# First normalisation as two whole-chunk products, eps and negation on GpSimd, a ninth column in the top eight

**Profile.** The page is one execution under the profiler, slowest core; times in us unless marked ns, Lnnn a source line. Parts: engine busy times, 40 slices in busy tenths (PEclk is TensorE's granted clock), DMA queues, the critical chain, the costliest instruction groups (busy, mean ns, idle before and its releaser), DMA issues.

```text
span 364.3 us, 6276 instructions
## 1 busy us (share of the span) xinstructions
PE 330.8 (91%) x1623; PEld 251.5 (69%) x1623; DVE 311.0 (85%) x872; ACT 214.9 (59%) x452; POOL 222.1 (61%) x226
## 2 busy tenths in 40 slices
PE   8778868888668999999999999999999999999993
PEld 4567657776555667777777777777777777777661
DVE  3776799997796579999999999999999999999564
ACT  1355877666757756565665656565656656565441
POOL 3122366554474568685868777686858687877440
PEclk9999999999969999999999999999999999999998
DMA  4470000000001689192939476674939393855034
GB/s 130 129 186 0 3 1 14 17 1 18 14 16 30 149 162 211 34 216 57 213 76 184 102 150 136 116 169 83 196 56 226 80 198 77 175 113 117 0 104 130
DMA packets 24598, 37.26 MB, mean 102 GB/s; under 512 B 9968, under 2 KB 20352, under 8 KB 21248
## 3 DMA queue, kind: packets, MB, share of 16 engines
q1 hardware_dynamic: 24576, 37.00, 46.4%
HBM read 33.82 MB, written 3.17 MB: 102 GB/s over the span
## 4 chain that ended last, share of the span: by engine, by line
POOL 37%; issue 24%; PE 14%; ACT 11%; DVE 8%; DMA 3%; POOLq 1%; SPq 0%; ACTq 0%; DVEq 0%
POOL weighted L483 29%; ACT xn L521 3%; POOL wd_lo L493 2%; POOL gu_lo L491 2%; DVE hidden L1054 2%; ACT hid_hi L599 2%; ACT probs L548 2%; PE bank L805 2%; PE bank L763 2%; POOL gu_lo L489 2%; PE bank L689 1%; DMA ga_all<-ga_dram 1%; POOL rstd L420 1%; DMA x_all<-x 1%; PE bank L709 1%
## 5 line engine op out<-in xcount | busy, mean ns | idle before, releaser
L483 POOL TENSOR_TENSOR weighted<-silu,comb_b 128x512 f32<-128x512 f32 x104 | 135.4, 1302 | 58.9 <-ACT silu L584 58.7
L584 ACT ACTIVATE silu<-bank 128x512 f32<-128x512 f32 x112 | 67.0, 598 | 46.3 <-PE bank L787 45.9
L785 PE MATMUL bank<-h_hi,gu_lo 128*128 128x512 f32 x224 | 93.4, 417 | 0.3 <-issue 0.2
L1059 DVE TENSOR_TENSOR hid_lo<-hidden,hid_hi 128x512 fp32r<-128x512 f32 x98 | 81.6, 833 | 11.0 <-ACT hid_hi L599 3.2
L786 PE MATMUL bank<-h_lo,gu_hi 128*128 128x512 f32 x224 | 88.7, 396 | 0.0
L787 PE MATMUL bank<-h_hi,gu_hi 128*128 128x512 f32 x224 | 88.6, 395 | 0.0
L599 ACT CAST hid_hi<-hidden 128x512 fp32r<-128x512 f32 x98 | 61.0, 622 | 46.1 <-DVE hidden L1054 45.7
L1054 DVE TENSOR_TENSOR hidden<-bank,weighted 128x512 f32<-128x512 f32 x104 | 70.6, 679 | 6.9 <-POOL weighted L483 6.7
L1066 DVE TENSOR_TENSOR acc<-bank,acc 128x512 f32<-128x512 f32 x106 | 71.5, 675 | 0.1
L785 PEld LDWEIGHTS bank<-h_hi,gu_lo 128*128 128x128 f32 x224 | 42.2, 188 | 24.5 <-DVE hidden L1054 12.9
L787 PEld LDWEIGHTS bank<-h_hi,gu_hi 128*128 128x128 f32 x224 | 42.2, 188 | 10.2
(11 more groups left out here) (168 smaller groups left out, 484.4 us busy)
## 6 DMA issues: line engine op xcount, KB each, us to landing
comb_b<-comb_dram SPq DMA_DIRECT2D x52, 512.0 KB, 6.9
x_all<-x SPq DMA_DIRECT2D x8, 256.0 KB, 6.7
out<-y SPq DMA_DIRECT2D x8, 256.0 KB, 2.3
gu_raw<-w_gu SPq DMA_DIRECT2D x28, 64.0 KB, 4.0
comb_dram<-combT SPq DMA_DIRECT2D x8, 128.0 KB, 2.3
wd_raw<-w_down SPq DMA_DIRECT2D x26, 32.0 KB, 3.2
ga_all<-ga_dram SPq DMA_DIRECT2D x1, 768.0 KB, 6.3
wmod_sb<-wmod SPq DMA_DIRECT2D x1, 384.0 KB, 3.4
```

The source lines that it names most:

```text
L483: nc.gpsimd.tensor_tensor(weighted[c % 2][:], silu[c % 2][:], comb_b[u][:, chunk_cols(c)], ALU.mult).then_inc(weighted_done, 1)
L584: nc.scalar.activation(silu[c % 2][:], gate_ps[c % 2][:], ACT.Silu).then_inc(silu_done, 1)
L785: nc.tensor.matmul(dst[:], gu_lo[u][:, half, :], hi, start=True, stop=False)
L1059: v.tensor_tensor(hid_lo[c % 2][:], hidden[c % 2][:], hid_hi[c % 2][:], ALU.subtract).then_inc(low_done, 1)
```

**Starting point.**

| | before |
|---|---|
| median of 3 runs (lowest to highest) | 368.44 us (365.36 to 370.01) |
| the profiled execution, its span | 366.13 us, 364.3 us |
| TensorE busy | 330.8 us (91%) |
| VectorE busy | 311.0 us (85%) |
| ScalarE busy | 214.9 us (59%) |
| GpSimd busy | 222.1 us (61%) |
| VectorE busy, 40 to 60 us and 60 to 80 us | 19.21 and 18.93 of 20 us |
| VectorE busy, 80 to 100 us | 15.82 of 20 us |
| TensorE busy, 40 to 60 us and 60 to 80 us | 15.14 and 16.98 of 20 us |

**Reference program.**

```python
def _layernorm(x, axis=-1, eps=1e-05):
    m = jnp.mean(x, axis=axis, keepdims=True)
    v = jnp.var(x, axis=axis, keepdims=True)
    return (x - m) / jnp.sqrt(v + eps)

h = _layernorm(x, axis=-1) * (1 + ca) + sa
x = x + ga * _L0_attn_ref(h, Wk, Wq, Wv)
h = _layernorm(x, axis=-1) * (1 + cb) + sb
x = x + gb * _L0_ffn_ref(h, ...)
# in the router of the second part:
topk_w, topk_i = lax.top_k(masked_scores, K)                      # K = 6 of 64
topk_w = topk_w / (topk_w.sum(axis=-1, keepdims=True) + 1e-08)
```

**Patch.** The rows of the first normalisation are made by two products of a whole chunk (512 columns) instead of four instructions of 128 columns: a subtraction of the mean, which doesn't wait for the reciprocal deviation, and a multiplication. The addition of eps, in both normalisations, and the negation of the mean, in the second, go from VectorE to GpSimd. The router's 1e-8 becomes a constant ninth column of `top`, which the sum over the six largest takes in, so that one of the router's steps goes.

```diff
-ROUTE_STEPS = 10
+ROUTE_STEPS = 9
...
-        top = sb("top", [P, TPC, 8])
+        top = sb("top", [P, TPC, 9])
...
             def deviation(k, c):
 
-                pool.wait_ge(var_done[k], c + 1)
+                pool.wait_ge(mean_done[k], c + 1)
+                if k == 1:
+                    nc.gpsimd.tensor_scalar(neg_mean[:], mv[1][:, :, 0], -1.0, None, ALU.mult)
+                    wait(pool, xn_done[1], c)
+                link(nc.gpsimd.tensor_scalar(veps[k][:], mv[k][:, :, 1], EPS, None, ALU.add))
                 nc.gpsimd.tensor_tensor(rstd[k][:], veps[k][:], half_neg[:], ALU.pow).then_inc(rstd_done[k], 1)
...
+            v.memset(top[:, :, 8:], 1e-8)
...
             def mean_variance(k, c):
                 dve.wait_ge(stats_done[k], c + 1)
+                if k == 1:
+                    wait(dve, shift_done, c)
...
-            def variance_eps(k, c):
-                dve.wait_ge(mean_done[k], c + 1)
-                if k == 1:
-                    wait(dve, xn_done[1], c)
-                if k == 1:
-                    v.tensor_scalar(neg_mean[:], mv[1][:, :, 0], -1.0, None, ALU.mult)
-                v.tensor_scalar(veps[k][:], mv[k][:, :, 1], EPS, None, ALU.add).then_inc(var_done[k], 1)
-
             def normalised_rows(c):
 
+                dve.wait_ge(mean_done[0], c + 1)
+                wait(dve, xnT_done[0], c)
+                v.tensor_tensor(xn[0][:], x_all[:, tiles(c), :], mv[0][:, :, 0:1].broadcast_to([P, TPC, D]),
+                                ALU.subtract).then_inc(centred, 1)
                 dve.wait_ge(rstd_done[0], c + 1)
-                wait(dve, xnT_done[0], c)
-                for t in range(TPC):
-                    ins = v.tensor_scalar(xn[0][:, t, :], x_all[:, TPC * c + t, :], mv[0][:, t, 0:1],
-                                          rstd[0][:, t:t + 1], ALU.subtract, ALU.mult)
-                ins.then_inc(xn_done[0], 1)
+                dve.wait_ge(centred, c + 1)
+                v.tensor_tensor(xn[0][:], xn[0][:], rstd[0][:].unsqueeze(2).broadcast_to([P, TPC, D]),
+                                ALU.mult).then_inc(xn_done[0], 1)
...
                 elif step == 8:
                     ins = v.tensor_reduce(wsum[:], top[:, :, 8 - TOPK:], AX_X, ALU.add)
-                elif step == 9:
-                    ins = v.tensor_scalar(wsum[:], wsum[:], 1e-8, None, ALU.add)
```

More of the change, by code:

```diff
@@ L196, in build @@
         wqk_ready = sem("wqk_ready")
-        var_done = [sem(f"var{n}_done") for n in (1, 2)]
+        centred = sem("centred")
         rstd_done = [sem(f"rstd{n}_done") for n in (1, 2)]
@@ L994, in route @@
                     for t in range(TPC):
-                        ins = v.max(top[:, t, :], masked[:, t, :])
+                        ins = v.max(top[:, t, 0:8], masked[:, t, :])
                 elif step == 7:
                     for t in range(TPC):
-                        ins = v.match_replace(rest[:, t, :], top[:, t, :], masked[:, t, :], 0.0)
+                        ins = v.match_replace(rest[:, t, :], top[:, t, 0:8], masked[:, t, :], 0.0)
                 elif step == 8:
                     ins = v.tensor_reduce(wsum[:], top[:, :, 8 - TOPK:], AX_X, ALU.add)
-                elif step == 9:
-                    ins = v.tensor_scalar(wsum[:], wsum[:], 1e-8, None, ALU.add)
                 else:
@@ L1014, in _ @@
             mean_variance(0, 0)
-            variance_eps(0, 0)
             normalised_rows(0)
@@ L1101, in _ @@
                     route(d, 8)
-                if has_a:
-                    variance_eps(0, a)
                 if has_d:
@@ L1107, in _ @@
                     sum_inverses(b)
-                if has_d:
-                    route(d, 10)
                 if i == 0:
@@ L1133, in _ @@
                     mean_variance(1, b)
-                    variance_eps(1, b)
                 if has_r:
@@ L1154, in _ @@
             route(c, 9)
-            route(c, 10)
             dve.wait_ge(picked, NC_)
```

**After the run.** Change in run time: +0.59%.

| | before | after |
|---|---|---|
| median (lowest to highest) of 16 runs each | 368.09 us (365.36 to 370.01) | 370.12 us (368.56 to 371.17) |
| after over before, 95% interval | | 1.0059 (1.0036 to 1.0083) |
| profiled execution, its span | 366.13 us, 364.3 us | 368.71 us, 366.7 us |
| VectorE busy | 311.0 us (85%) | 306.3 us (84%) |
| GpSimd busy | 222.1 us (61%) | 230.7 us (63%) |

What follows compares the result with a forecast made beforehand. The steady chain of waits was taken to run through ScalarE's second normalisation and the products around it. A 1.0 us VectorE gain and 0.8 us GpSimd loss gave 0.2 us less; forecast 367.8 us, range 365.0 to 370.2 us.

Steps and rivals of the forecast that it cites:

- Where the change acts: First 107 us only; the path runs over VectorE and GpSimd about three times, near the first stage's start and end.
- the rival that the prediction named: About 376 us: products contend with GpSimd, VectorE paces all eight chunks, gated weights held up; slower by over 2%: 0.03.
- The loss on GpSimd: Two operations and a wait ahead of the second power: 0.6 us instead of 0.34 us, about three times, 0.8 us lost.
- The gain on VectorE: First stage: some 2 us less work, more where the subtraction fills the 5.0 us power wait; 1.0 us counted.
- the bound of 15.5 us: Most the two products on VectorE would cost over the stage, at 0.97 us each; the four row instructions took 11.4 us.
- Contention of the products with GpSimd: In the rival at about 376 us, VectorE's two products take 1.4 us each beside GpSimd; slower by over 2%: 0.03.
- The sum: Whole kernel: VectorE's gain and GpSimd's loss make 0.2 us less, nothing beside the earlier runs' spread of 4.65 us.

**Why the prediction was wrong.**

The forecast was 367.8 us and no difference, in a range of 365.0 to 370.2 us; measured were 370.12 us, inside the range, but 0.59% more than before (interval 0.36 to 0.83%) where a small gain had been added up. The main cause is an order on GpSimd. Its list held the gated weights of a chunk behind the power of the second normalisation, although they do not need it, and TensorE waits for them. The change made that power start later in two ways: two more operations and a wait stand ahead of it on GpSimd, and the two products take longer on VectorE ahead of the mean and variance that it needs. With the gated weights moved ahead of the power, the kernel before took 363.88 us and the changed one 363.54 us: with the weights out of that place the loss is gone. The exchange of the two steps took the kernel before to 0.9902 of its time (0.9874 to 0.9930), and the changed kernel from 1.0059 to 0.9883 (0.9861 to 0.9905) of the same.

Two steps of the prediction failed: it counted the longer way over GpSimd at three places only and put what stands behind the power at nothing, and it counted a gain of 1.0 us on VectorE.

- *Where the change acts: failed.* The prediction took the path over GpSimd to be critical only near the start and the end of the first stage, about three times, since the profile's chain of waits ran elsewhere in the steady part. The chain shows only who came last. TensorE waited for the gated weights in seven of eight chunks already (7.9 us in all), and in all eight after the change (9.6 us). With only eps and negation moved to GpSimd, the chain went over GpSimd and VectorE in the steady part too, until about 86 us, a round took 11.3 us instead of 10.7 us, and the kernel took 371.15 us, 0.9% more than before. This is half of the rival that the prediction named (the longer way over GpSimd holds up the gated weights, VectorE becomes the pacemaker), at less than its 376 us.
- *The loss on GpSimd, put at 0.8 us.* Between mean and variance and the power 0.6 us were forecast and 0.69 us measured, against 0.34 us before; three times the added 0.35 us is 1.05 us. The power itself grew from 1.01 to 1.11 us in the mean. So the single size was nearly right; the count of chunks and the missing look at what stands behind the power were not. With eps and negation back on VectorE, of both normalisations or of the second alone, the kernel took 1.0032 of the time before (at least 1.0001) in both cases, so no part of the loss can be put down to the eps of the first normalisation.
- *The gain on VectorE, counted as 1.0 us: failed.* VectorE did become freer, by 4.7 us, and more than forecast: the two products cost 12.3 us in all and not the bound of 15.5 us. But with only the products and the ninth column changed, the kernel is 0.3% slower than before, not faster (1.0032, 1.0004 to 1.0061). On the path they cost: where neither waited for the power, ahead of the fourth chunk's gated weights, the products took 1.40 us where the four row instructions took 1.03 us. TensorE's wait for these weights shows it to the hundredth: 1.78 us before, 2.15 us with the products alone, 2.24 us with eps and negation alone, 2.61 us with both. Nor did the subtraction fill the wait for the power: the multiplication still waits 4.9 us over the stage, against 5.0 us before.
- *Contention of the products with GpSimd, the other half of the rival.* It shows, but smaller. The multiplication took 0.69 us at 43.34 us of the span with GpSimd idle and 1.03 us at 65.85 us beside one of GpSimd's products; over the stage it took 0.84 us in the mean and at most 1.22 us, against 1.4 us each. The other direction the prediction did not name: a power that began at 28.09 us, 0.08 us behind the subtraction, took 1.50 us; with only eps and negation moved, and no subtraction, the power at that place (28.04 us) took 1.04 us. The Trainium skill, "SBUF — State Buffer", section "SBUF: two separate sides", says that a VectorE operation with two operands in SBUF and a GpSimd operation that reads SBUF take a shared port pair in turn, the whole instruction long. These lengths agree in direction; no run here separates the port from other causes.
- *The sum.* A gain of 1.0 us and a loss of 0.8 us make 368.2 us from the 368.44 us before, not 367.8 us; no term stands for the other 0.4 us.

What stays open: how the loss divides between the longer waits and TensorE's clock behind them. The waits' sum over the stage does not follow the time: with eps and negation back on VectorE it was 6.0 us, less than the 7.9 us before, in a slower kernel. In the profile of the changed kernel the clock was at its lower level for part of 50 to 54 us, and the two groups of products there took 3.6 us instead of 2.0 us along the chain. Keeping TensorE busy there held the clock at 1.00 in the profiled execution, and the stage behind started 1.4 us earlier in it; over the runs the time stayed at 370.05 us. But the mean granted clock over those runs was 0.979, against 0.977 for the changed kernel and 0.981 for the kernel before, so the clock as a part of the loss is neither shown nor ruled out.

**What to carry to other kernels.**

Before work is moved to an engine with slack, read its list from the insertion point on and ask who waits for what stands behind: small operations in an in-order list can delay all later steps, also those that need nothing from them. A wait that appears in nearly every chunk can be nearly critical even where the chain of waits doesn't pass it. If such a step has its inputs early, try moving it ahead before anything else: here 367.63 us became 363.88 us by an exchange of two steps. And less busy time on a full engine is no gain by itself: what counts is when the result that others wait for is ready.

**What the runs showed that was not expected.**

- A fall of TensorE's granted clock does not follow from the length of one wait. After 2.15 us of waiting at the same step the product took 1.68 us with both additions of eps back on VectorE and 1.13 us with that of the second normalisation alone back. Ahead of the second chunk's product the kernel before waited 2.37 us without a fall; with the second addition alone back the wait was 2.36 us, and the products behind it ran at the lower level for a while (0.79 in the mean from 26 to 34 us).
- Even four columns on GpSimd are no free work: the addition of eps, 128x4, took 166 ns in the mean on VectorE and 294 ns on GpSimd. The Trainium skill, "Perfetto Trace Analysis", section "Optimizing GPSIMD Operations", advises other engines where possible, since GpSimd is generally slower; the trace agrees. What cost here, though, was the place in the list: with the gated weights ahead of them, the kernel that has these operations on GpSimd took no longer than the one that has them on VectorE (363.54 and 363.88 us).
